# One B product of four rows instead of two of two, and the statistics of x1 ahead of the scans

### What does this kernel compute?

```python
def step(h, xs):
    d_t, B_t, C_t, u_t = xs
    dA = jnp.exp(d_t[..., None] * A)
    h = dA * h + (d_t * u_t)[..., None] * B_t[:, None, :]
    y = jnp.einsum('bdn,bn->bd', h, C_t)
    return (h, y)
...
x = x + _L0_conv_ref(_gn(x), ...)     # layer 0: the recurrence above over all 16384 positions, 256 channels, 16 states
x = x + _L1_conv_ref(_gn(x), ...)     # layer 1: needs mean and variance of x after layer 0, per group of channels
```

### Which lines change?

`times_b` issues one instruction over all four rows instead of two over two rows each. Its semaphore `s_p` then counts one per product; only the very first unit (`first_unit`) still counts two, so the counts are `count + 1`. The product waits for all four scans of the unit before, and the first scan of a unit waits for the whole product. In `layer0` the statistics of x1 move from behind the even scans of the third pair to between its product and those scans.

```diff
+        def multiplied(count):
+
+            return count + 1 if count > 0 else 0
...
-                since(sp, s_p, 2 * (PAIRS * (n - 1) + 2 * (half + 1)))
+                since(sp, s_p, multiplied(PAIRS * (n - 1) + 2 * (half + 1)))
...
-                    pe.wait_ge(s_p, 2 * (PAIRS * (n - 2) + 3))
+                    pe.wait_ge(s_p, multiplied(PAIRS * (n - 2) + 3))
...
-                since(pe, s_p, 2 * (PAIRS * n + p))
+                since(pe, s_p, multiplied(PAIRS * n + p))
...
-                b = brep.rearrange("p (o l) -> p o l", o=1).to_broadcast([P, 2, L])
-                for pair in range(2):
-
-                    since(dve, s_scan, 4 * at - 2 + 2 * pair)
-                    V.tensor_tensor(four[:, 2 * pair:2 * pair + 2, :], b, durep[:, 4 * half + 2 * pair:4 * half + 2 * pair + 2, :],
-                                    ALU.mult).then_inc(s_p, 1)
+                b = brep.rearrange("p (o l) -> p o l", o=1).to_broadcast([P, 4, L])
+
+                since(dve, s_scan, 4 * at)
+                V.tensor_tensor(four, b, durep[:, 4 * half:4 * half + 4, :], ALU.mult).then_inc(s_p, 1)
...
                 for e in range(4):
-                    if e % 2 == 0:
-                        dve.wait_ge(s_p, 2 * at + e // 2 + 1)
+                    if e == 0:
+                        dve.wait_ge(s_p, multiplied(at + 1))
...
                 if real(i):
                     times_b(i, 2)
-                    scan(i, 2)
                 if real(i - 1):
                     stats_of_x1(i - 1)
                 if real(i):
+                    scan(i, 2)
                     scan_odd(i, 2)
```

More of the change, by code:

```diff
@@ L382, in load_features @@
                     if f in (3, 4):
-                        sp.wait_ge(s_p, 2 * PAIRS * NT)
+                        sp.wait_ge(s_p, multiplied(PAIRS * NT))
                         sp.wait_ge(s_po, PAIRS * NT)
```

### Where does the old version spend its time?

How to read it: one execution, slowest core, us unless ns; L and a number is a source line. 1 busy time by engine, 2 the same in 40 slices (tenths; PEclk the granted TensorE clock), 3 DMA queues, 4 the chain that set the end, 5 groups by cost and what they waited for, 6 DMA issues and landing times. The chain is left out here.

```text
span 2177.8 us, 30046 instructions; the slowest of 8 cores (2164.2 to 2177.8 us)
## 1 busy us (share of the span) xinstructions
PE 1719.7 (79%) x10650; PEld 520.7 (24%) x10650; DVE 2024.2 (93%) x1716; ACT 1538.5 (71%) x2283; POOL 1613.8 (74%) x434
## 2 busy tenths in 40 slices
PE   3677777787777777778878787788865589999997
PEld 2222222222222222222222222222221112222221
DVE  4699999999999999999999999999999688889996
ACT  1666777777667766776676776766764379999997
POOL 3399999999999999999999999999999500000000
PEclk9789888888888888888887888878885799999999
DMA  6756555566655656666555566565555301000001
GB/s 206 173 142 146 141 139 137 143 150 153 149 142 141 161 137 147 146 151 147 141 142 136 137 144 155 145 152 142 148 148 113 126 21 33 14 12 12 12 12 16
DMA packets 146724, 261.98 MB, mean 120 GB/s; under 512 B 21776, under 2 KB 22256, under 8 KB 146576
## 3 DMA queue, kind: packets, MB, share of 16 engines
q1 hardware_dynamic: 142208, 253.84, 47.4%
q0 software_dynamic: 3504, 5.89, 1.7%
q10 hardware_dynamic: 864, 0.34, 0.1%
HBM read 211.75 MB, written 48.23 MB: 119 GB/s over the span
## 5 line engine op out<-in xcount | busy, mean ns | idle before, releaser
L1059 POOL TENSOR_TENSOR arena<-arena 128x2048 f32<-128x2048 f32 x255 | 1061.1, 4177 | 52.1 <-DVE arena L1233 51.3
L915 ACT ACTIVATE ps<-arena,a_neg 128x512 f32<-128x512 f32 x512 | 346.4, 689 | 392.1 <-DVE arena L1233 390.9
L1242 DVE TENSOR_TENSOR_SCAN arena<-ps,carried,arena 128x512 f32<-128x512 f32 x512 | 612.7, 1258 | 0.0
L1233 DVE TENSOR_TENSOR_SCAN arena<-arena,carried,ps 128x512 f32<-128x512 f32 x508 | 607.4, 1257 | 0.0
L1073 POOL TENSOR_TENSOR arena<-arena 128x2048 f32<-128x2048 f32 x128 | 533.7, 4170 | 40.6 <-DMA arena<-du_d 40.6
L592 PE MATMUL ps<-arena,sel 128*32 128x512 f32 x2048 | 275.3, 643 | 94.6 <-ACT ps L888 47.5
L1088 POOL DMA_DIRECT2D out<-arena x16 | 13.9, 868 | 439.6 <-ACT arena L1011 439.6
L904 ACT ACTIVATE arena<-arena,a_neg 128x512 f32<-128x512 f32 x512 | 326.4, 709 | 5.0 <-DMA arena<-delta_d 4.6
L1213 DVE TENSOR_TENSOR ps<-ps,arena 128x1024 f32<-128x1024 f32 x254 | 297.3, 1215 | 14.3 <-PE ps L576 14.3
L1332 DVE SCALAR_TENSOR_TENSOR arena<-arena,neg_p 128x2048 f32<-128x2048 f32 x128 | 295.0, 2343 | 0.5 <-PE ps L737 0.4
L1000 ACT ACTIVATE arena<-ps,b2t 128x1024 f32<-128x1024 f32 x256 | 271.8, 1117 | 32.4 <-PE ps L737 32.1
(11 more groups left out here) (154 smaller groups left out, 1649.5 us busy)
## 6 DMA issues: line engine op xcount, KB each, us to landing
arena<-du_d SPq DMA_DIRECT2D x252, 256.0 KB, 4.8
arena<-delta_d SPq DMA_DIRECT2D x252, 256.0 KB, 6.0
arena<-c_d SPq DMA_DIRECT2D x256, 128.0 KB, 4.5
arena<-b_d SPq DMA_DIRECT2D x256, 64.0 KB, 2.4
delta_d<-arena SPq DMA_DIRECT2D x32, 512.0 KB, 3.6
du_d<-arena SPq DMA_DIRECT2D x32, 512.0 KB, 4.4
arena<-in_x SPq DMA_DIRECT2D x16, 512.0 KB, 16.3
xr<-in_x SPq DMA_DIRECT2D x32, 256.0 KB, 2.7
```

What stands on the lines that cost most here:

```text
L915: A(four[:, e, :], drep[:, 4 * half + e, :], ACT.Exp, scale=a_neg[:, 4 * half + e, g:g + 1]).then_inc(s_dAo, 1)
L1059: nc.gpsimd.tensor_tensor(hc[at % CR], H[at % HR], c, ALU.mult).then_inc(s_ch, 1)
L1233: V.tensor_tensor_scan(H[2 * at % HR][:, e, :], dA[at % DR][:, e, :], four[:, e, :], carried[:, m, e:e + 1], ALU.mult, ALU.add).then_inc(s ...
L1242: V.tensor_tensor_scan(H[(2 * at + 1) % HR][:, e, :], four[:, e, :], dBu[at % BR][:, e, :], carried[:, m, e:e + 1], ALU.mult, ALU.add).the ...
```

### What were the times without the change?

| what | number |
|---|---|
| time, three runs | 2170.61, 2171.6, 2221.76 us |
| profiled execution: its own time | 2179.6 us |
| its span (slowest core, 5; all cores) | 2177.8 us (2164.2 to 2177.8) |
| VectorE busy | 2024.2 us (93%) |
| GpSimd busy | 1613.8 us (74%) |
| ScalarE busy, TensorE busy | 1538.5 us (71%), 1719.7 us (79%) |
| the product, 128 x 1024, x254 | 297.3 us, 1215 ns each; idle before it 14.3 us |
| the scans, even and odd, 128 x 512 | 607.4 and 612.7 us, 1257 and 1258 ns each |
| the gate, 128 x 512 (400 to 1400 us) | 679 ns each |
| the statistics, 128 x 512 (400 to 1400 us) | 666 ns each |

### What was expected?

VectorE, almost never idle in the first layer, was taken as the bound. Chain 0.58 plus second and third products 0.09 made 0.67 us a tile, 21 us over 31 tiles; 14/20 of it, about 15, gave 2187 us, range 2172 to 2202.

### Did it help?

Run time went up by 1.1%.

The kernel after took 2197.4 us (median of 4 runs, 2195.9 to 2199.0) against 2171.7 us, a ratio of 1.011 with a 95% interval of 1.0083 to 1.0136: about 25 us slower. Its profiled execution took 2195.9 us, with a span of 2194.1 us on the slowest core.

A forecast was written before the change was run, and what follows sets the result against it.

The forecast's parts named there:

- idle VectorE time is lost time: In the first layer VectorE is almost never idle, so a pause of VectorE costs time.
- The second wait decides: VectorE's wait for replicated B before the fourth product, 7.9 us over a thousand; moved statistics delay its chain 0.58 us a tile.
- 14 of 20 tiles: Share of tiles where the wait for B occurred; the forecast took 14/20 of 21 us, about 15.
- The own wait, estimated at 0.12 us: Each product waits for the scan just before it: 0.09 us overlap lost plus 0.03 after the end, per exposed wait.
- the fourth product's own wait hides in the chain: At the fourth product the wait for the scan just ahead adds nothing, since the product waits for B anyway.
- The hiding place ahead of `step_u`: VectorE's idle time before `step_u`, 8.5 us over a thousand, was to hide both waits at the first product.
- The saving of one instruction, 0.05 us: One product over four rows was estimated to take 2.29 us against 2.34 for two, saving 0.05 each.
- The rival, that own waits cost nothing and the kernel takes 2166 us: Chain has slack in most tiles of undisturbed cores, own waits cost nothing, savings give about 2166 us; no separate chance given.

### Why was the prediction right on the time, and which of its terms was too small?

The kernel became about 25 us slower, for two causes of about equal size. The first is that VectorE now waits for the instruction that it issued just before: each product waits for the last of the four scans ahead of it, and the first scan behind a product waits for the whole product (at a tile's first product, where nothing stands between the two). The second is the moved statistics. They put back the third pair's scans, and with them the chain by which the fourth product gets its B: ScalarE's odd decays, the table load and SiLU, TensorE's z product, the replicated B. So that product now waits for B in every tile.

The runs that separate the two are compared by the median span of the cores whose mean granted clock was 0.87 or more. The kernel before took 2165.9 us there. With the statistics moved alone, which is the second cause without the first, it took 2181.8: 16 us. With the whole change, but B replicated ahead of the z product, it took 2182.1: again 16 us. There the chain is shorter and the fourth product starts 0.12 us behind the scans, which is hardly more than its own wait, so this is close to the first cause without the second. The two overlap at the fourth product, which starts 0.40 us behind the scans with the statistics moved alone and 0.39 with the whole change: its own wait, 0.2 us a tile, is hidden behind B there. 16 + 16 - 6 makes 26 us, and the whole change took 2192.3 (on other chips). That waits for the instruction just ahead cost time by themselves is shown by the kernel before with nothing changed but the count that the first product waits for: 2185.3 instead of 2166.5 us.

The sum for a tile, by the rows of core 0 and core 5: the first three products start about 0.21 us later (from 0.08 ahead of the scans' end to 0.10 to 0.13 behind it), 0.62; the fourth goes from 0.08 ahead to 0.39 behind, 0.47; the scans behind the first product start 0.18 later, the product's shorter time already counted; the other three merged products give back 0.04 each, 0.12; and the wait ahead of `step_u`, 0.33 a tile on core 0 (9.9 us in 30 tiles), disappears. That makes 0.8 us a tile; measured were 0.76 (50.71 to 51.47 us).

- **The direction, and that idle VectorE time is lost time: right.** 2187 us was forecast with a range of 2172 to 2202; 2197.4 was measured. The sum behind it came to 15 us, and about 25 were lost.
- **"The second wait decides": half right.** The prediction gave 0.58 of its 0.67 us a tile to the chain. The chain costs about that: the fourth product moved by 0.47 us, and the statistics alone took 16 us. But it doesn't decide: with the chain shortened to hardly more than the own wait, 16 us of the loss stayed.
- **"14 of 20 tiles": a count that didn't carry.** The prediction took 14/20 of its sum, since a wait for B occurred in so many tiles. That count was of core 5, the one with the lowest granted clock (0.867) before. In the same 1000 us core 0 had no such wait, cores 1 to 3 had one or two, and cores 4, 6 and 7 had 8 to 12, mostly of 0.2 us. In the stretch of core 5 that the prediction read, the granted clock was 0.81, and the two z and two B products took 1.31 and 1.23 us; at 1.00 in the kernel after they took 1.10 and 1.02. By the kernel after, the chain frees the product 0.39 us behind the scans' end; the statistics put the scans 0.60 us back; so before, at that clock, it was ready 0.21 us ahead of the end, and the product could start 0.08 us ahead: a slack of 0.13 us. The move used that up in every tile, and no fraction of the tiles escaped.
- **The own wait, estimated at 0.12 us: mis-sized, and this is the step that failed.** The estimate took ScalarE's start, 0.03 us behind a scan's end, for VectorE's own. VectorE starts 0.10 to 0.13 us behind its own instruction, and with the lost overlap that is about 0.2 us. For the second and third product the prediction put 0.24 us a tile, less 0.15 saved, which left 0.09; measured were 0.40, less 0.12. The Trainium skill, Perfetto Trace Analysis, DVE / Act Engine Instruction, says that the next instruction may prefetch once the one ahead has executed, while the end in the profile and the semaphore come only after the writes are acknowledged; the trace agrees in kind, with 0.08 us of overlap against 0.13 us of gap.
- **That the fourth product's own wait hides in the chain: right,** by the 0.40 and 0.39 us above.
- **The hiding place ahead of `step_u`: right.** That wait went from 5.4 us in 20 tiles of core 0 to nothing (9.9 in 30 tiles), so it took up most of the first product's two waits, 0.4 us a tile.
- **The saving of one instruction, 0.05 us: nearly right.** 2.30 us against 2.34 in the records, 0.04 in the start-to-start distance.
- **The rival, that own waits cost nothing and the kernel takes 2166 us:** refuted by the changed count alone, 19 us on cores at the higher clock.

With the four-row product alone, the statistics left behind the scans, cores at the higher clock took 2188.1 us, 22 us more than before. That is 6 us above the first cause in the whole change, since there the statistics stand between the third product and its scans and keep them from waiting; without them these scans start 0.18 us later in every tile.

Still open is why TensorE's granted clock fell in the chain when two products had the late waits and the statistics stood ahead of the scans (0.56 and 0.69 in two stretches, against 1.00 in one of the kernel after). In both kernels TensorE had sat idle 1.8 to 1.9 us before the z product. Open too is why the mean granted clock of the whole execution was higher after the change, 0.904 to 0.909 in all runs against 0.867 to 0.885 in the profiled execution before.

### What carries over to other kernels?

On an engine that is never idle, count for every instruction whether it waits for the one just ahead of it: here that cost five times what one instruction fewer saved, and the page hardly showed it as idle time; compare starts with ends in the timeline. A split into halves with staggered waits, or a small unrelated instruction put between, hides it. And before an unrelated instruction is moved to fill a gap, look at which other engines are released by what it now delays, on more than the slowest core: here the move spares one such wait, some 6 us, and cost 16 us by the chain when made alone.

### What did the runs show of the hardware?

- VectorE's own wait: an instruction that depends on the one ahead starts 0.10 to 0.14 us behind the end of its record; an independent one starts 0.08 to 0.09 us ahead of it. ScalarE, released by the same kind of scan, started 0.03 us behind its end.
- One product over four rows in PSUM took 2.30 us, two over two rows 2.34 us together, 2.36 to 2.37 where the first had to wait.
- Two z and two B products took 1.10 and 1.02 us at a granted clock of 1.00; in the stretch with 0.56 the B products alone took 1.71 us, and the wait of VectorE behind them grew from 0.39 to 1.99 us.
